# GpSimd adds layer 0's states to x in place and splits from there, in a two-layer residual RNN on one core

## The chip, the core and the metric

The kernel runs on one core of one Trainium2 chip. The metric is the device time of one execution in microseconds. Engines are TensorE (PE, with its weight loads as PEld), VectorE (DVE), ScalarE (ACT), GpSimd (POOL) and SyncE (SP).

## What is computed

Two recurrent layers, each with a residual, over x of shape (2, 2048, 512):

```
def layer(x, h0, Wx, Wh, b):
    xW = einsum('ntd,dh->nth', x, Wx) + b
    h[t] = tanh(h[t-1] @ Wh + xW[t])        # 2048 steps, h[-1] = h0
    return h
x = x + layer(x, cond, L0_Wx, L0_Wh, L0_b)
x = x + layer(x, cond, L1_Wx, L1_Wh, L1_b)
```

All is float32. The batch is 2, both widths are 512.

## The kernel before, in words

x lies on SBUF for the whole kernel as X, with features on partitions: 128 chunks of U = 16 time steps, each chunk 128 partitions x 128 float32 (4 blocks of features, 16 steps, 2 rows of the batch). A chunk has four parts of four steps (PARTS). The work is a pipeline over the two layers: in turn c layer 0 does chunk c while layer 1 does chunk c - 1, their steps alternating.

Matmuls take float16. Every float32 operand is split in two float16 terms, HI (its rounding) and LO (what is left), and TensorE multiplies by both.

**TensorE** does for each chunk and layer a projection (project, L444, 32 matmuls of 64 columns) of the chunk's input by Wx, and then 16 steps (step, L457, 32 matmuls of 32 columns each) by Wh. Its loop over c (L490) is written out in this order: wait for x_ready of layer 1 and for sum_ready of layer 1, project(1) of chunk c - 1, 16 pairs of steps, wait for x_ready of layer 0, project(0) of chunk c + 1. So the two projections stand back to back, layer 0's first, at what is called the boundary between two chunks below. After the loop, project(1) of the last chunk and layer 1's last 16 steps follow.

**VectorE** adds the terms of a step from PSUM (total, L396) and makes the LO term of each state (remainder, L402). **ScalarE** takes the tanh three times: the HI term (L316), the full state in PSUM (L318) and the full state in SBUF, h_chunk (L323), which ends with an increment of h_stored. Before it overwrites a part of h_chunk it waits for h_used of that layer and part.

**GpSimd** prepares the inputs of the projections and adds the states to x, in an order written out by hand in turn(c):

- split_x0(c + 1): the next chunk's split for layer 0, a CAST (L213) and, behind wait_apart on it, a subtraction (L215), which raises x_ready of layer 0.
- fetch_x1(c): a copy of chunk c of X to the fixed buffer x_next (L221).
- split_x1(c, part) for each of the four parts, as soon as layer 0's states of the part are stored: x_next + h_chunk to x_part HI in float16 (L228), the same sum in float32 to x_sum (L230), a wait for both, x_sum - HI to x_part LO (L233), which raises x_ready of layer 1 by four, and a copy of x_sum to chunk c of X (L235), which raises h_used.
- add_states(c - 1, part) for each part: layer 1's states are added to chunk c - 1 of X (L241), which SyncE then stores.

Two ways of waiting are used. pool.wait_ge alone ahead of an operation; and wait_apart(what, value), which is the wait and an increment of a semaphore of its own behind it:

```
def wait_apart(what, value):

    pool.wait_ge(what, value)
    pool.sem_inc(pool_waited, 1)
```

GpSimd's turns 1 to 126 are a loop on the chip (Fori), where the address of a chunk and the numbers waited for come from registers; turns 0, 127 and 128 are written out with constants. On TensorE, chunk c's part 3 is needed by project(1) at the boundary right after step 15 of layer 0 and of layer 1, and the projection of layer 0.

Of the kernel before, what the change touches and what calls it, by code (L numbers as in the profile page):

```python
# [5 lines left out]
def residual_rnn_pair(nc, x_t, cond_t, wx0, wh0, b0, wx1, wh1, b1, out_t):  # L6
# [6 lines left out]
    fp32 = mybir.dt.float32  # L13
    fp16 = mybir.dt.float16
    ALU = mybir.AluOpType
# [3 lines left out]
    P = 128  # L19
    D = wx0.shape[0]  # L20
    M = D // P
    B = cond_t.shape[1] // M
    U = 16
# [3 lines left out]
    HI, LO = 0, 1  # L27
# [5 lines left out]
    PARTS = tuple(slice(u, u + 4) for u in range(0, U, 4))  # L33
# [19 lines left out]
    with ExitStack() as ctx:  # L53
        def sb(name, shape, dt):
            return ctx.enter_context(nc.sbuf_tensor(name, shape, dt))

        def sem(name):
            return ctx.enter_context(nc.semaphore(name))

        def per_layer(make, name, *args):  # L60
            return [make(f"{name}{l}", *args) for l in L]
# [10 lines left out]
        b_part = per_layer(sb, "b_part_", [P, P], fp16)  # L72
        b_select = sb("b_select", [P, M, U, B], fp16)
        x_part = per_layer(sb, "x_part_", [P, M, U, S, B], fp16)
        x_next = sb("x_next", [P, M, U, B], fp32)
        x_sum = sb("x_sum", [P, M, U, B], fp32)
        h_wide = [[sb(f"h_wide_{l}_{odd}", [P, M, NW], fp16) for odd in range(2)] for l in L]
        h_part = [[h[:, :, 0:S * B].rearrange("p m (s b) -> p m s b", s=S) for h in hs] for hs in h_wide]
        h_chunk = per_layer(sb, "h_chunk_", [P, M, U, B], fp32)
# [45 lines left out]
        b_step = sem("b_step")  # L125
        h0_hi = sem("h0_hi")
        x0_hi = sem("x0_hi")
        x1_next = sem("x1_next")
        x1_sums = sem("x1_sums")
        x_ready = per_layer(sem, "x_ready_")  # L130
        proj_done = per_layer(sem, "proj_done_")
# [3 lines left out]
        h_stored = per_layer(sem, "h_stored_")  # L135
        h_ready = [[sem(f"h_ready_{l}_{h}") for h in range(H)] for l in L]
        h_used = [[sem(f"h_used_{l}_{part}") for part in range(len(PARTS))] for l in L]
# [8 lines left out]
        def steps_done(turn, u):  # L146
            return turn * U + (u + 1)
# [8 lines left out]
        def used(l, c, part):  # L156
            return (c + 1 + l) * U + (PARTS[part].start + 1)
# [36 lines left out]
        def _(pool):  # L194
# [8 lines left out]
            def chunk(c):  # L203
                return X[:, bass.ds(c * CW, CW)].rearrange("p (m u b) -> p m u b", m=M, u=U)
# [6 lines that stand above are left out]
            def split_x0(c):  # L211

                nc.gpsimd.tensor_copy(x_part[0][:, :, :, HI, :], chunk(c)).then_inc(x0_hi, 1)  # L213
                wait_apart(x0_hi, c + 1)
                nc.gpsimd.tensor_tensor(x_part[0][:, :, :, LO, :], chunk(c), x_part[0][:, :, :, HI, :],  # L215
                                        ALU.subtract).then_inc(x_ready[0], U)

            def fetch_x1(c):

                wait_apart(h_used[0][-1], used(0, c - 1, len(PARTS) - 1))  # L220
                nc.gpsimd.tensor_copy(x_next[:, :, :, :], chunk(c)).then_inc(x1_next, 1)  # L221
                pool.wait_ge(x1_next, c + 1)

            def split_x1(c, part):
                now = PARTS[part]
                parts_done = c * len(PARTS) + (part + 1)
                pool.wait_ge(h_stored[0], steps_done(c, now.stop - 1))
                nc.gpsimd.tensor_tensor(x_part[1][:, :, now, HI, :], x_next[:, :, now, :], h_chunk[0][:, :, now, :],  # L228
                                        ALU.add).then_inc(x1_sums, 1)
                nc.gpsimd.tensor_tensor(x_sum[:, :, now, :], x_next[:, :, now, :], h_chunk[0][:, :, now, :],  # L230
                                        ALU.add).then_inc(x1_sums, 1)
                pool.wait_ge(x1_sums, 2 * parts_done)
                nc.gpsimd.tensor_tensor(x_part[1][:, :, now, LO, :], x_sum[:, :, now, :], x_part[1][:, :, now, HI, :],  # L233
                                        ALU.subtract).then_inc(x_ready[1], now.stop - now.start)
                nc.gpsimd.tensor_copy(chunk(c)[:, :, now, :], x_sum[:, :, now, :]).then_inc(h_used[0][part], U)  # L235

            def add_states(c, part):
                now = PARTS[part]
                wait_apart(h_stored[1], steps_done(c + 1, now.stop - 1))
                wait_apart(h_used[0][part], used(0, c, part))  # L240
                nc.gpsimd.tensor_tensor(chunk(c)[:, :, now, :], chunk(c)[:, :, now, :], h_chunk[1][:, :, now, :],  # L241
                                        ALU.add).then_inc(h_used[1][part], U)

            def turn(c, split0=True, layer0=True, layer1=True):
                if split0:
                    wait_apart(proj_done[0], c + 1)
                    split_x0(c + 1)
                if layer0:
                    if not isinstance(c, int) or c >= 1:
                        wait_apart(proj_done[1], c)  # L250
                    fetch_x1(c)
                    for part in range(len(PARTS)):
                        split_x1(c, part)
                if layer1:
                    for part in range(len(PARTS)):
                        add_states(c - 1, part)
# [279 lines left out]
```

## Time and profile before

| | before |
|---|---|
| device time, median of 3 runs | 3578.3 us (3577.35 to 3580.61) |
| the profiled execution, its own time | 3578.78 us |
| its span, first to last instruction | 3577.0 us |
| mean granted TensorE clock | 0.996 |
| TensorE busy | 3544.0 us, 99% |
| ScalarE busy | 2755.5 us, 77% |
| VectorE busy | 2461.0 us, 69% |
| GpSimd busy | 700.7 us, 20%, 2957 instructions |

Busy time counts the operations on data; register, branch, semaphore and DMA-issuing instructions are not in it. The span is what the profile shows of one execution; its own time is 1.8 us longer. Matmuls overlap, so that the time between the starts of two of them says more than the duration of one.

### The profile page before, as it was taken

The page shows a single profiled execution, that of the slowest core. Times are in us where ns is not written, and L with a number is a line of the kernel's source. Part 1 is how long each engine was busy: PE and PEld are TensorE (multiplying, and loading weights), DVE is VectorE, ACT ScalarE, POOL GpSimd, SP SyncE. Part 2 cuts the span into 40 slices and gives each one's busy share as a digit, 9 for nine tenths or more (in the row PEclk, how much of TensorE's full clock was granted, in tenths as well). Part 3 has the DMA queues.
Part 4 walks back from the last instruction along what each step waited for, and adds up shares of the span by engine and source line. Part 5 has one row for each costly group of instructions (what it writes and reads, how often), then busy time and mean ns, then how long its engine had stood idle before and what let it go on. Part 6 is the DMA issues. An engine that isn't in the chain of part 4 may idle for free.

```text
span 3577.0 us, 331759 instructions
## 1 busy us (share of the span) xinstructions
PE 3544.0 (99%) x139298; PEld 3538.6 (99%) x139298; DVE 2461.0 (69%) x16425; ACT 2755.5 (77%) x20498; POOL 700.7 (20%) x2957
## 2 busy tenths in 40 slices
PE   7999999999999999999999999999999999999998
PEld 7999999999999999999999999999999999999998
DVE  6666666666666666666666666666666666666665
ACT  6777777777777777777777777777777777777776
POOL 2121112111211122111211121112111211121111
PEclk9999999999999999999999999999999999999998
DMA  3000000000000000000000000000000000000000
GB/s 143 0 0 0 0 0 0 0 0 0 23 0 0 0 0 0 0 0 0 0 23 0 0 0 0 0 0 0 0 0 23 0 0 0 0 12 0 6 3 4
DMA packets 3972, 21.26 MB, mean 6 GB/s; under 512 B 472, under 2 KB 1008, under 8 KB 3312
## 3 DMA queue, kind: packets, MB, share of 16 engines
q1 hardware_dynamic: 3952, 20.99, 1.4%
q8 instruction: 13, 0.21, 0.0%
q14 instruction: 7, 0.06, 0.0%
HBM read 12.60 MB, written 8.39 MB: 6 GB/s over the span
## 4 chain that ended last, share of the span: by engine, by line
PE 99%; DVE 1%; issue 0%; ACT 0%; DMA 0%; POOL 0%; SPq 0%; POOLq 0%; ACTq 0%
PE banks L457 92%; PE banks L444 7%; DVE z_sum L396 0%; DVE h_wide L402 0%; DMA w_f_x<-wx 0%; DVE w_part_h L366 0%; ACT h_wide L316 0%; DVE w_part_x L366 0%; ACT h_banks L318 0%; DVE b_tmp L354 0%; DVE b_rest L359 0%; DVE b_part L357 0%; ACT w_part_x L299 0%; SPq L167 0%; POOLq L53 0%
## 5 line engine op out<-in xcount | busy, mean ns | idle before, releaser
L457 PE MATMUL banks<-h_wide,w_part_h 128*128 128x32 f16 x131072 | 3310.1, 176 | 17.5 <-DVE h_wide L402 13.6
L457 PEld LDWEIGHTS banks<-h_wide,w_part_h 128*128 128x128 f16 x131072 | 3296.5, 96 | 21.5 <-DVE h_wide L402 16.7
L316 ACT ACTIVATE h_wide<-z_sum 128x4 f16<-128x4 f32 x8192 | 1691.5, 206 | 813.7 <-DVE z_sum L396 293.1
L396 DVE TENSOR_REDUCE z_sum<-banks 128x4 f32<-128x24 f32 x8192 | 1494.8, 182 | 953.1 <-PE banks L457 303.3
L402 DVE TENSOR_TENSOR h_wide<-h_banks,h_wide 128x4 f16<-128x4 f32 x8193 | 1288.8, 157 | 155.3 <-ACT h_banks L318 4.1
L318 ACT ACTIVATE h_banks<-z_sum 128x4 f32<-128x4 f32 x8192 | 1297.3, 158 | 0.0
L323 ACT ACTIVATE h_chunk<-z_sum 128x8 f32<-128x8 f32 x4096 | 791.3, 193 | 0.0
L228 POOL TENSOR_TENSOR x_part<-x_next,h_chunk 128x32 f16<-128x32 f32 x512 | 129.2, 252 | 2657.0 <-ACT h_chunk L323 2657.0
L444 PE MATMUL banks<-x_part,w_part_x 128*128 128x64 f16 x8224 | 272.4, 193 | 1.9 <-POOLq L289 1.5
L444 PEld LDWEIGHTS banks<-x_part,w_part_x 128*128 128x128 f16 x8224 | 259.3, 98 | 3.2 <-POOLq L289 1.6
L241 POOL TENSOR_TENSOR X<-X,h_chunk 128x32 f32 (+1 forms) x512 | 128.3, 251 | 79.4 <-ACT h_chunk L323 26.0
L233 POOL TENSOR_TENSOR x_part<-x_sum,x_part 128x32 f16<-128x32 f32 x512 | 128.4, 251 | 74.0
L230 POOL TENSOR_TENSOR x_sum<-x_next,h_chunk 128x32 f32<-128x32 f32 x512 | 128.6, 251 | 0.0
L235 POOL COPY X<-x_sum 128x32 f32 (+1 forms) x512 | 106.9, 209 | 0.1
L215 POOL TENSOR_TENSOR x_part<-X,x_part 128x128 f16<-128x128 f16 (+1 forms) x128 | 58.7, 458 | 23.8 <-POOL x_part L213 23.8
L213 POOL CAST x_part<-X 128x128 f16 (+1 forms) x128 | 37.2, 291 | 37.2 <-issue 31.1
L221 POOL COPY x_next<-X 128x128 f32 (+1 forms) x128 | 37.1, 290 | 1.0 <-PE banks L444 0.9
L436 PE MATMUL banks<-b_select,b_part 128*128 128x128 f16 x2 | 0.6, 278 | 9.7 <-DVE b_part L357 9.7
L436 PEld LDWEIGHTS banks<-b_select,b_part 128*128 128x128 f16 x2 | 0.2, 118 | 9.6 <-issue 9.6
L366 DVE SCALAR_TENSOR_TENSOR w_part_x<-w_f_x,w_part_x 128x512 f16<-128x512 f32 x8 | 5.6, 717 | 3.2 <-ACT w_part_x L299 3.2
L299 ACT ACTIVATE w_part_x<-w_f_x 128x512 f16<-128x512 f32 x8 | 4.7, 617 | 2.3 <-DMA w_f_x<-wx 2.3
L299 ACT ACTIVATE w_part_h<-w_f_h 128x512 f16<-128x512 f32 x8 | 4.8, 618 | 1.5 <-DMA w_f_h<-wh 1.5
(19 smaller groups left out, 15.4 us busy)
## 6 DMA issues: line engine op xcount, KB each, us to landing
X<-x_t SPq DMA_DIRECT2D x1, 8064.0 KB, 27.4
out_t<-X SPq DMA_DIRECT2D x3, 2048.0 KB, 7.5
w_f_x<-wx SPq DMA_DIRECT2D x4, 512.0 KB, 4.5
w_f_h<-wh SPq DMA_DIRECT2D x4, 512.0 KB, 6.0
out_t<-X SPq DMA_DIRECT2D x1, 1024.0 KB, 4.4
out_t<-X SPq DMA_DIRECT2D x1, 512.0 KB, 2.8
out_t<-X SPq DMA_DIRECT2D x1, 256.0 KB, 2.0
X<-x_t SPq DMA_DIRECT2D x1, 128.0 KB, 4.1
```

What stands on the lines that cost most here:

```text
L228: nc.gpsimd.tensor_tensor(x_part[1][:, :, now, HI, :], x_next[:, :, now, :], h_chunk[0][:, :, now, :], ALU.add).then_inc(x1_sums, 1)
L230: nc.gpsimd.tensor_tensor(x_sum[:, :, now, :], x_next[:, :, now, :], h_chunk[0][:, :, now, :], ALU.add).then_inc(x1_sums, 1)
L233: nc.gpsimd.tensor_tensor(x_part[1][:, :, now, LO, :], x_sum[:, :, now, :], x_part[1][:, :, now, HI, :], ALU.subtract).then_inc(x_ready[1] ...
L235: nc.gpsimd.tensor_copy(chunk(c)[:, :, now, :], x_sum[:, :, now, :]).then_inc(h_used[0][part], U)
L241: nc.gpsimd.tensor_tensor(chunk(c)[:, :, now, :], chunk(c)[:, :, now, :], h_chunk[1][:, :, now, :], ALU.add).then_inc(h_used[1][part], U)
L316: nc.scalar.activation(h_part[l][(u + 1) % 2][:, half(h), HI, :], z[:, half(h), :], ACT.Tanh, scale=1.0 / WSCALE)
L318: nc.scalar.activation(h_out(l, h), z[:, half(h), :], ACT.Tanh, scale=1.0 / WSCALE).then_inc(tanh_done[l][h], 1)
L323: nc.scalar.activation(h_chunk[l][:, :, u, :], z[:, :, :], ACT.Tanh, scale=1.0 / WSCALE).then_inc(h_stored[l], 1)
L396: nc.vector.tensor_reduce(z_sum[l][u % 2][:, half(h), :], z_terms(l, h, u), AX.XY, ALU.add).then_inc(sum_ready[l][h], 1)
L402: nc.vector.tensor_tensor(part[:, half(h), LO, :], h_out(l, h), part[:, half(h), HI, :], ALU.subtract).then_inc(h_ready[l][h], 1)
L444: last = nc.tensor.matmul(xw_terms(l)[:, m, :, 0:S, :], w_part["x", l][:, k, w, m * P:(m + 1) * P], x_part[l][:, k, :, :, :], start=(m, k, ...
L457: last = nc.tensor.matmul(banks[:, at:at + NW], w_part["h", l][:, k, w, m * P:(m + 1) * P], h_wide[l][odd][:, k, :], start=(hk, m % MH, k, ...
```

## The change

GpSimd's work on layer 0's states is rewritten. fetch_x1 and the buffers x_next and x_sum are gone. A part now reads its piece of X directly: X + h_chunk to HI (L222 of the changed kernel), then, behind a wait for that operation, X + h_chunk in place to X (L224), then, behind a wait for this one, X - HI to LO (L226). The copy back to X is gone, and h_used is raised by a semaphore instruction of its own. All three waits are wait_apart. The wait between the first and the second operation is new: the second overwrites what the first reads.

```diff
--- before.py
+++ after.py
@@ -72,8 +72,6 @@
         b_part = per_layer(sb, "b_part_", [P, P], fp16)
         b_select = sb("b_select", [P, M, U, B], fp16)
         x_part = per_layer(sb, "x_part_", [P, M, U, S, B], fp16)
-        x_next = sb("x_next", [P, M, U, B], fp32)
-        x_sum = sb("x_sum", [P, M, U, B], fp32)
         h_wide = [[sb(f"h_wide_{l}_{odd}", [P, M, NW], fp16) for odd in range(2)] for l in L]
         h_part = [[h[:, :, 0:S * B].rearrange("p m (s b) -> p m s b", s=S) for h in hs] for hs in h_wide]
         h_chunk = per_layer(sb, "h_chunk_", [P, M, U, B], fp32)
@@ -125,7 +123,6 @@
         b_step = sem("b_step")
         h0_hi = sem("h0_hi")
         x0_hi = sem("x0_hi")
-        x1_next = sem("x1_next")
         x1_sums = sem("x1_sums")
         x_ready = per_layer(sem, "x_ready_")
         proj_done = per_layer(sem, "proj_done_")
@@ -215,24 +212,20 @@
                 nc.gpsimd.tensor_tensor(x_part[0][:, :, :, LO, :], chunk(c), x_part[0][:, :, :, HI, :],
                                         ALU.subtract).then_inc(x_ready[0], U)
 
-            def fetch_x1(c):
-
-                wait_apart(h_used[0][-1], used(0, c - 1, len(PARTS) - 1))
-                nc.gpsimd.tensor_copy(x_next[:, :, :, :], chunk(c)).then_inc(x1_next, 1)
-                pool.wait_ge(x1_next, c + 1)
-
             def split_x1(c, part):
                 now = PARTS[part]
                 parts_done = c * len(PARTS) + (part + 1)
-                pool.wait_ge(h_stored[0], steps_done(c, now.stop - 1))
-                nc.gpsimd.tensor_tensor(x_part[1][:, :, now, HI, :], x_next[:, :, now, :], h_chunk[0][:, :, now, :],
-                                        ALU.add).then_inc(x1_sums, 1)
-                nc.gpsimd.tensor_tensor(x_sum[:, :, now, :], x_next[:, :, now, :], h_chunk[0][:, :, now, :],
-                                        ALU.add).then_inc(x1_sums, 1)
-                pool.wait_ge(x1_sums, 2 * parts_done)
-                nc.gpsimd.tensor_tensor(x_part[1][:, :, now, LO, :], x_sum[:, :, now, :], x_part[1][:, :, now, HI, :],
+                x = chunk(c)[:, :, now, :]
+                hi = x_part[1][:, :, now, HI, :]
+                h = h_chunk[0][:, :, now, :]
+                wait_apart(h_stored[0], steps_done(c, now.stop - 1))
+                nc.gpsimd.tensor_tensor(hi, x, h, ALU.add).then_inc(x1_sums, 1)
+                wait_apart(x1_sums, 2 * parts_done - 1)
+                nc.gpsimd.tensor_tensor(x, x, h, ALU.add).then_inc(x1_sums, 1)
+                wait_apart(x1_sums, 2 * parts_done)
+                nc.gpsimd.tensor_tensor(x_part[1][:, :, now, LO, :], x, hi,
                                         ALU.subtract).then_inc(x_ready[1], now.stop - now.start)
-                nc.gpsimd.tensor_copy(chunk(c)[:, :, now, :], x_sum[:, :, now, :]).then_inc(h_used[0][part], U)
+                pool.sem_inc(h_used[0][part], U)
 
             def add_states(c, part):
                 now = PARTS[part]
@@ -248,7 +241,6 @@
                 if layer0:
                     if not isinstance(c, int) or c >= 1:
                         wait_apart(proj_done[1], c)
-                    fetch_x1(c)
                     for part in range(len(PARTS)):
                         split_x1(c, part)
                 if layer1:
```

The order of GpSimd's instructions shows it in the body of its loop, at the last part of a chunk. REGISTER_ALU and ISA are register work (of numbers waited for and of addresses); "waits" names a semaphore that is waited for ahead of the row. Before (x_part is layer 1's, h_chunk layer 0's; on L241 h_chunk is layer 1's):

```order
L227 REGISTER_ALU
L228 TENSOR_TENSOR x_part<-x_next,h_chunk 128x4x4x2 [waits h_stored_0]
L230 TENSOR_TENSOR x_sum<-x_next,h_chunk 128x4x8
L232 ISA
L233 TENSOR_TENSOR x_part<-x_sum,x_part 128x4x4x2 [waits x1_sums]
L235 ISA
L235 COPY X<-x_sum 128x4x8
L208 REGISTER_ALU [waits h_stored_1]
```

The same place in the changed kernel:

```order
L205 REGISTER_ALU
L222 ISA [waits h_stored_0]
L222 TENSOR_TENSOR x_part<-X,h_chunk 128x4x4x2
L205 ISA
L224 TENSOR_TENSOR X<-X,h_chunk 128x4x8 [waits x1_sums]
L226 TENSOR_TENSOR x_part<-X,x_part 128x4x4x2 [waits x1_sums]
L205 REGISTER_ALU [waits h_stored_1]
```

The register work for the first addition's address now stands behind the wait for the state, and between the first and the second addition there is a wait; the copy is gone. In the turns that are written out with constants there is no register work. There a part in the changed kernel is:

```order
L222 TENSOR_TENSOR x_part<-X,h_chunk 128x4x4x2 [waits h_stored_0]
L224 TENSOR_TENSOR X<-X,h_chunk 128x4x8 [waits x1_sums]
L226 TENSOR_TENSOR x_part<-X,x_part 128x4x4x2 [waits x1_sums]
```

The waits are the same as in the loop, with nothing between them and the operations. The instructions of the other engines are the same as before.

## Rows read from the trace of the kernel before

**Rows 1.** The page: busy times, and the start of the chain of waits.
```profile
PE 3544.0 (99%) x139298; PEld 3538.6 (99%) x139298; DVE 2461.0 (69%) x16425; ACT 2755.5 (77%) x20498; POOL 700.7 (20%) x2957
...
PE 99%; DVE 1%; issue 0%; ACT 0%; DMA 0%; POOL 0%; SPq 0%; POOLq 0%; ACTq 0%
PE banks L457 92%; PE banks L444 7%; DVE z_sum L396 0%; DVE h_wide L402 0%; DMA w_f_x<-wx 0%; DVE w_part_h L366 0%; ACT h_wide L316 0%; DVE w_part_x L366 0%; ACT h_banks L318 0%; DVE b_tmp L354 0%; DVE b_rest L359 0%; DVE b_part L357 0%; ACT w_part_x L299 0%; SPq L167 0%; POOLq L53 0%
```

**Rows 2.** The chain in order of time: start us, us, what.
```profile
1007.63 1.95 PE banks L444 x64
...
1009.59 25.63 PE banks L457 x1024
1037.17 25.63 PE banks L457 x1024
```

**Rows 3.** Timeline at one boundary: start us, us, engine, line, operation, count, idle.
```profile
1007.29 0.19 ACT L323 ACTIVATE h_chunk<-z_sum 128x8 f32<-128x8 f32 x1
...
1007.49 2.09 PE L444 MATMUL banks<-x_part,w_part_x 128*128 128x64 f16 x64
1007.57 0.25 POOL L228 TENSOR_TENSOR x_part<-x_next,h_chunk 128x32 f16<-128x32 f32 x1 [5.39 <-ACT h_chunk L323]
...
1007.77 0.25 POOL L230 TENSOR_TENSOR x_sum<-x_next,h_chunk 128x32 f32<-128x32 f32 x1
...
1008.17 0.25 POOL L233 TENSOR_TENSOR x_part<-x_sum,x_part 128x32 f16<-128x32 f32 x1
1008.36 0.21 POOL L235 COPY X<-x_sum 128x32 f32 x1
1008.69 1.31 POOL L241 TENSOR_TENSOR X<-X,h_chunk 128x32 f32 x4
```

**Rows 4.** The same boundary in narrow windows: matmuls and weight loads.
```profile
1008.16 0.37 PE L444 MATMUL banks<-x_part,w_part_x 128*128 128x64 f16 x7
...
1008.39 0.38 PE L444 MATMUL banks<-x_part,w_part_x 128*128 128x64 f16 x5
...
1008.47 0.99 PEld L444 LDWEIGHTS banks<-x_part,w_part_x 128*128 128x128 f16 x32
```

**Rows 5.** Two later boundaries: GpSimd's remainder and the weight load behind it.
```profile
1697.75 0.25 POOL L233 TENSOR_TENSOR x_part<-x_sum,x_part 128x32 f16<-128x32 f32 x1
...
1698.05 0.10 PEld L444 LDWEIGHTS banks<-x_part,w_part_x 128*128 128x128 f16 x1
...
3518.45 0.25 POOL L233 TENSOR_TENSOR x_part<-x_sum,x_part 128x32 f16<-128x32 f32 x1
...
3518.75 0.12 PEld L444 LDWEIGHTS banks<-x_part,w_part_x 128*128 128x128 f16 x2
```

**Rows 6.** Groups by form: count, busy us, mean ns, idle us before.
```profile
L230 POOL TENSOR_TENSOR x_sum<-x_next,h_chunk 128x32 f32<-128x32 f32 x512 | 128.6, 251 | 0.0
L233 POOL TENSOR_TENSOR x_part<-x_sum,x_part 128x32 f16<-128x32 f32 x512 | 128.4, 251 | 74.0
L241 POOL TENSOR_TENSOR X<-X,h_chunk 128x32 f32 x504 | 126.4, 251 | 53.4
...
L215 POOL TENSOR_TENSOR x_part<-X,x_part 128x128 f16<-128x128 f16 x126 | 57.5, 456 | 23.4 <-POOL x_part L213 23.4
L221 POOL COPY x_next<-X 128x128 f32 x126 | 36.5, 290 | 0.9 <-PE banks L444 0.9
L213 POOL CAST x_part<-X 128x128 f16 x126 | 36.5, 290 | 31.6 <-issue 31.1 <-PE banks L444 0.6
```

**Rows 7.** Timeline of GpSimd after the boundary, up to the next chunk's first part.
```profile
1010.25 0.29 POOL L213 CAST x_part<-X 128x128 f16 x1 [0.25 <-issue]
1010.72 0.45 POOL L215 TENSOR_TENSOR x_part<-X,x_part 128x128 f16<-128x128 f16 x1 [0.18 <-POOL x_part L213]
1011.12 0.29 POOL L221 COPY x_next<-X 128x128 f32 x1
1015.91 0.25 POOL L228 TENSOR_TENSOR x_part<-x_next,h_chunk 128x32 f16<-128x32 f32 x1 [4.50 <-ACT h_chunk L323]
1016.12 0.25 POOL L230 TENSOR_TENSOR x_sum<-x_next,h_chunk 128x32 f32<-128x32 f32 x1
```

**Rows 8.** Timeline of GpSimd in the last chunk of layer 0.
```profile
3546.03 0.25 POOL L233 TENSOR_TENSOR x_part<-x_sum,x_part 128x32 f16<-128x32 f32 x1
3546.23 0.21 POOL L235 COPY X<-x_sum 128x32 f32<-128x32 f32 x1
3546.39 0.87 POOL L241 TENSOR_TENSOR X<-X,h_chunk 128x32 f32<-128x32 f32 x4
```

**Rows 9.** Timeline in the tail: the last state of a part and its add.
```profile
3555.61 0.20 ACT L323 ACTIVATE h_chunk<-z_sum 128x8 f32<-128x8 f32 x1
...
3556.07 0.25 POOL L241 TENSOR_TENSOR X<-X,h_chunk 128x32 f32<-128x32 f32 x1 [8.81 <-ACT h_chunk L323]
```

**Rows 10.** Timeline of the first boundary, outside the loops.
```profile
40.20 0.25 POOL L233 TENSOR_TENSOR x_part<-x_sum,x_part 128x32 f16<-128x32 f32 x1
...
40.86 0.13 PEld L436 LDWEIGHTS banks<-b_select,b_part 128*128 128x128 f16 x1
...
40.91 0.13 PEld L444 LDWEIGHTS banks<-x_part,w_part_x 128*128 128x128 f16 x1
```

**Rows 11.** TensorE's one wait for GpSimd, at the last chunk.
```profile
3547.03 2.90 PE L444 MATMUL banks<-x_part,w_part_x 128*128 128x64 f16 x64 [1.53 <-POOLq L289]
```

**Rows 12.** Windows of TensorE: stretch, us, busy (instructions), granted clock, DMA.
```profile
2000.00:3000.00 1000.00, 1000.00 (x39437) 1.00 0.01 2
3547.00:3548.00 1.00, 0.97 (x32) 0.95 0.00 0
3548.00:3549.00 1.00, 1.00 (x23) 0.50 0.23 66
3549.00:3550.00 1.00, 1.00 (x27) 0.50 0.00 0
3550.00:3551.00 1.00, 0.79 (x30) 0.50 0.00 0
3551.00:3553.00 2.00, 1.27 (x44) 0.92 0.03 8
```

## The prediction

> **What bounds the kernel now.** I read the engine totals and the chain of waits first, then the chain in order of time, then the timeline at one chunk boundary. TensorE is busy in 99% of the span and makes 99% of the chain, GpSimd is busy in 20% [rows 1]. In order of time the chain repeats every 27.58 us: 1,024 recurrent matmuls in 25.63 us and the 64 matmuls of the two projections in 1.95 us [rows 2]. So removed GpSimd work is worth nothing by itself; the question is whether GpSimd stands in front of TensorE anywhere. It does at one place. Layer 1's projection of a chunk needs x_part of all four parts, and the last part needs the state of step 15, which comes just before the boundary.
>
> The timeline there shows a relay without slack [rows 3]. ScalarE's h_chunk ends at 1007.29 + 0.19 = 1007.48. GpSimd's three operations start at 1007.57, 1007.77 and 1008.17, and the third, which raises x_ready of layer 1, ends at 1008.17 + 0.25 = 1008.42. TensorE meanwhile does layer 0's projection from 1007.49. The matmuls of this projection are (0.37 - 0.19) / 6 = 0.03 apart; the five that follow from 1008.39 take 0.38 - 0.19 = 0.19 from first start to last, where four steps of 0.03 would be 0.12. That is a hole of 0.07 us behind the matmul of 1008.39, and the first weight load of layer 1's projection starts at 1008.47, 0.05 after GpSimd's end [rows 4]. At 1698.05 the weight load again stands 0.05 after GpSimd's end (1697.75 + 0.25), and at 3518.75 too (3518.45 + 0.25 = 3518.70) [rows 5]. TensorE already waits for GpSimd there; whatever the relay gains in length, TensorE loses. GpSimd's loop makes 126 such turns (the forms with x126, and 504 adds at four a turn) [rows 6].
>
> **The change, part by part.**
>
> The removed copies. COPY to x_next (0.29 us a chunk) comes after layer 0's split, some 4.5 us before its first reader; the write-back COPY (0.21) starts after the third operation has started, at 1008.36 [rows 3, 6, 7]. Neither is in the relay: zero. Where the cover goes (nothing else of GpSimd's work moves forward to TensorE), still zero. The read of X instead of x_next costs nothing in the operation: the add that reads and writes X takes 0.251 like those from fixed places [rows 6].
>
> The first add of a part. Before, its wait for the state is in the operation itself and its address is fixed: 1007.57 - 1007.48 = 0.09. Now the order shows a separate wait and then register work (the address of the chunk) between the state and the add. The same separate wait stands between layer 0's CAST and its subtraction: 23.4 / 126 = 0.186 idle [rows 6]. Register work: an add of layer 1's states in the loop comes every (1.31 - 0.25) / 3 = 0.353, in the last chunk with numbers known ahead every (0.87 - 0.25) / 3 = 0.207; two register instructions for 0.146, 0.073 each [rows 3, 8]. So 0.186 + 0.073 - 0.09 = +0.169. From below: the register work costs nothing, 0.186 - 0.09 = +0.096. From above: in the last chunk an add starts 0.26 after the state with two separate waits (3556.07 - 3555.61 - 0.20) [rows 9]; 0.26 + 0.073 - 0.09 = +0.243. I take the middle, as CAST's wait is the nearest in form.
>
> The sum behind the first add. Before, it starts 0.21 after it, overlapped (1015.91 to 1016.12) [rows 7]. Now it waits for its end: 0.251 + 0.186 - 0.21 = +0.227. From below with the plain wait's gap, 74.0 / 512 = 0.145 [rows 6]: +0.186. This is the added wait; behind it on GpSimd stand only the part's own sum and remainder, layer 1's adds and the next chunk's split, all with microseconds to spare, but TensorE stands behind the remainder.
>
> The remainder behind the sum. The wait was there already with 0.145 of gap; now it is the separate one: 0.186 - 0.145 = +0.041, from below 0.
>
> The mark h_used, formerly on the copy, now by itself after the subtraction is issued: ScalarE asks for it when that part of h_chunk is written again, 12 or more steps later: zero.
>
> Sum a boundary: 0.169 + 0.227 + 0.041 = 0.437 us; from 0.096 + 0.186 = 0.282 to 0.243 + 0.227 + 0.041 = 0.511. Times 126: 55.1 us, from 35.5 to 64.4. The same relay in parts 0 to 2 of a chunk ends microseconds ahead of need: zero.
>
> On the duration the Trainium skill would say otherwise: "GPSIMD Engine Reference", section 3.1, measures a GpSimd add of 2,048 elements at 4497 ns; in proportion 32 elements are 70 ns, an estimate by that page, which would leave of the second term 0.07 + 0.186 - 0.21 = 0.05 and of the sum 0.26 a boundary, 33 us. The rows decide: 0.251 for 32 elements and 0.456 for 128 [rows 6], so a fixed part of some 0.18 that does not shrink.
>
> The three other boundaries. The first one stands outside the loop: GpSimd's remainder ends at 40.20 + 0.25 = 40.45 and the first weight load of the projection comes at 40.91, behind one of the bias at 40.86 [rows 10]; without register work the relay there grows by 0.096 + 0.227 + 0.041 = 0.36, to 40.81 and 40.86 with the handover: zero. Chunk 127's split is not at a boundary's edge, but TensorE waits for GpSimd once there, 1.53 us for the mark behind the last adds [rows 11]: 0.36 more of relay less one copy in the queue (0.20): +0.2 us. Start and tail have no such relay: zero.
>
> The profiled execution took 3578.78 us (span 3577.0 and 1.8 around it): 3578.8 + 55.1 + 0.2 = 3634.1. The median of the runs is 0.5 lower, so I forecast 3633.6. By the bounds: 3578.3 + 35.7 = 3614 and 3578.3 + 64.6 = 3643.
>
> **The rivals.**
>
> 1. The relay gets shorter, faster than before. With the waits in instructions of their own GpSimd could have each operation at hand the moment it is released, and the whole would be 0.09 + 3 x 0.251 = 0.84 and two gaps, against 0.94 now. It decides where the two gaps together are under 0.10 us; where they are under 0.03, the hole of 0.07 closes: 126 x 0.07 = 8.8 us, 3569.5. Against it: no gap of a released GpSimd operation in the rows is under 0.145 [rows 6]. Chance 0.02.
>
> 2. TensorE's hole is its own: the branch of its loop and the wait for sum_ready stand at the same place, and GpSimd's end 0.05 earlier would be chance. The relay would then have slack, and no change (3578) comes where it covers 0.44. Against it: 0.05 at three boundaries as far apart as 1008, 1698 and 3518, and the longer relay passes any slack that a hole of 0.07 allows. Chance 0.02.
>
> 3. Clock falls. After TensorE's one long idle stretch of 1.53 us, with the full 2.4 GHz before it, the granted clock stood at 0.50, which is the 1.2 GHz level, from 3548 to 3551 [rows 11, 12]. If a stall of 0.5 did that at each boundary: in those 3 us 23 + 27 + 30 = 80 matmuls ran, against 39,437 / 1000 x 3 = 118 at full clock [rows 12]; 38 matmuls are 0.97 us a boundary, at most 122 us more: up to 3756. The Trainium skill, "TensorE: Matmul & The Clock Gate", Part 1, has the gate at one of two levels by how busy TensorE has recently been. For it: the fall came after an idle wait. Against it: TensorE stays busy for over 27 of 28 us, the stall is a third of that one, and in 3551 to 3553 the clock was back at 0.92 with TensorE busy for only 1.27 of 2 us [rows 12]. Chance 0.04.
>
> 4. By the page's proportion only, or with half of the operations' cost hidden: 3611. Chance 0.02.
>
> 5. Longer gaps: every in-loop wait drags both register instructions behind it, 0.26 + 0.146 - 0.09 = 0.316 for the first add and 0.584 a boundary: 126 x 0.584 = 73.6, 3652. Chance 0.04.
>
> That the change doesn't do what it says is excluded: the order shows three operations a part, the wait between the two adds, and no copy.
>
> **How the numbers follow.** The forecast's mechanism, between its bounds, has 0.86; the rivals 0.02, 0.02, 0.04, 0.02 and 0.04. The range is the forecast's bounds, 3614 to 3643, which leaves out 0.14. About 0.2% (7 us) is what a measurement of this kernel can tell from no change. Faster 0.02, same 0.02, slower 0.96.
>
> **What the changed profile would show.** Of part 3 at each boundary: the state to first add 0.26, first add to sum 0.44 from start to start instead of 0.21, sum to remainder 0.44 instead of 0.40, the remainder's end some 1.37 us after the state instead of 0.94; the weight load 0.05 behind it; a chunk in 28.02 us instead of 27.58; TensorE still at 25.63 for a chunk's steps; granted clock near 1.00 up to the last boundary. VectorE's and ScalarE's operations unchanged. I am wrong if the chunk's period stays at 27.58, if the first add starts under 0.15 after the state, or if the steps between boundaries lengthen.

## The result, and the profile after

| | before | changed |
|---|---|---|
| device time, median | 3578.3 us | 3634.05 us (3632.32 to 3634.44) |
| ratio to before | 1 | 1.0155, 95% interval 1.0144 to 1.0166 |
| span of the profiled execution | 3577.0 us | 3632.3 us |
| GpSimd busy | 700.7 us | 613.9 us, 2317 instructions |
| mean granted TensorE clock | 0.996 | 0.997 |

The kernel became 55.8 us slower while GpSimd works 87 us less. The page of the changed kernel answers to [rows 1]; its last row is the group of the projections' matmuls.

```profile
PE 3557.1 (98%) x139298; PEld 3537.8 (97%) x139298; DVE 2455.7 (68%) x16425; ACT 2755.4 (76%) x20498; POOL 613.9 (17%) x2317
...
PE 92%; POOL 3%; issue 2%; ACT 2%; DVE 1%; POOLq 1%; DMA 0%; SPq 0%; ACTq 0%
...
L436 PE MATMUL banks<-x_part,w_part_x 128*128 128x64 f16 x8224 | 285.6, 194 | 44.1 <-POOL x_part L226 41.8
```

TensorE was 99% of the chain and GpSimd nothing; now GpSimd holds 3%, with "issue" 2% around it, and the projections' matmuls stand idle for 41.8 us behind L226, the remainder. At the boundary, as in [rows 3]:

```profile
1022.56 0.19 ACT L315 ACTIVATE h_chunk<-z_sum 128x8 f32<-128x8 f32 x1
...
1022.76 1.09 PE L436 MATMUL banks<-x_part,w_part_x 128*128 128x64 f16 x32
...
1023.01 0.25 POOL L222 TENSOR_TENSOR x_part<-X,h_chunk 128x32 f16<-128x32 f32 x1 [5.28 <-ACT h_chunk L315]
...
1023.45 0.25 POOL L224 TENSOR_TENSOR X<-X,h_chunk 128x32 f32 x1 [0.19 <-POOL x_part L222]
1023.88 0.25 POOL L226 TENSOR_TENSOR x_part<-X,x_part 128x32 f16<-128x32 f16 x1 [0.18 <-POOL X L224]
1024.18 0.81 PEld L436 LDWEIGHTS banks<-x_part,w_part_x 128*128 128x128 f16 x26 [0.45 <-POOL x_part L226]
```

The state ends at 1022.56 + 0.19 = 1022.75. The first addition starts 0.26 later (0.09 before), the sum 0.44 behind it (0.20), the remainder 0.43 behind the sum (0.40) and ends at 1024.13, 1.38 after the state (0.94 before); the weight load of layer 1's projection follows at 1024.18, again 0.05 behind. Layer 0's projection began at 1022.76 and is long done. The totals of the waits:

```profile
POOL X L224 <- POOL x_part L222: 95.5, 512, 0.2
POOL x_part L226 <- POOL X L224: 91.7, 512, 0.2
PEld banks L436 <- POOL x_part L226: 56.9, 127, 0.5
```

The idle shares of matmuls and weight loads differ since a modelled end of one operation covers a part of the gap; the period is the surer measure. Layer 1's projection starts at 1052.20 in the next chunk, 1024.18 + 28.02, and that matches the forecast of 28.02 against 27.58 before. The chunk's 1,024 recurrent matmuls are as long as ever (25.79 us here, to the end of the last one; the 25.63 of [rows 2] runs only to the start of the next matmul):

```profile
1052.20 1.11 PE L436 MATMUL banks<-x_part,w_part_x 128*128 128x64 f16 x32 [0.33 <-POOL x_part L226]
1053.15 25.79 PE L449 MATMUL banks<-h_wide,w_part_h 128*128 128x32 f16 x1024
```

126 x (28.02 - 27.58) = 55.4 us, and the spans differ by 55.3.

The first boundary, outside the loops, as in [rows 10], with its state and first addition:

```profile
38.97 0.19 ACT L315 ACTIVATE h_chunk<-z_sum 128x8 f32<-128x8 f32 x1
...
39.70 0.25 POOL L222 TENSOR_TENSOR x_part<-X,h_chunk 128x32 f16<-128x32 f32 x1 [6.27 <-ACT h_chunk L315]
...
40.56 0.25 POOL L226 TENSOR_TENSOR x_part<-X,x_part 128x32 f16<-128x32 f32 x1 [0.18 <-POOL X L224]
40.86 0.45 PEld L436 LDWEIGHTS banks<-x_part,w_part_x 128*128 128x128 f16 x8 [0.23 <-POOL x_part L226]
```

The same state and addition before:

```profile
39.32 0.19 ACT L323 ACTIVATE h_chunk<-z_sum 128x8 f32<-128x8 f32 x1
...
39.59 0.25 POOL L228 TENSOR_TENSOR x_part<-x_next,h_chunk 128x32 f16<-128x32 f32 x1 [6.56 <-ACT h_chunk L323]
```

The remainder ends at 40.81 and the weight load comes at 40.86, where it was 40.91 before. These are the times that were forecast, but not for the reason given: the state that the relay starts from ended 0.35 earlier than before (39.16 for 39.51), and behind the state the weight load stands at 1.70 instead of 1.40. So TensorE lost 0.30 us there, hidden by a start-up that happened to run ahead. The first addition starts 0.54 behind the state (0.08 before) although no register work stands there; why is open.

The last wait, as in [rows 11, 12], with the remainder and the adds ahead of it and windows of the granted clock behind it:

```profile
3601.62 0.25 POOL L226 TENSOR_TENSOR x_part<-X,x_part 128x32 f16<-128x32 f32 x1 [0.18 <-POOL X L224]
3601.93 0.94 POOL L234 TENSOR_TENSOR X<-X,h_chunk 128x32 f32<-128x32 f32 x4
...
3602.66 0.52 PE L436 MATMUL banks<-x_part,w_part_x 128*128 128x64 f16 x12 [1.93 <-POOLq L281]
...
2000.00:3000.00 1000.00, 988.06 (x38826) 1.00 0.01 2
3604.00:3605.00 1.00, 1.00 (x23) 0.50 0.02 4
```

It grew from 1.53 to 1.93 us, and the clock fell behind it to its lower level, as before. Up to there it stood at 1.00, through all boundaries.

### The profile page after: what moved, and what is told of

Read it like the earlier page. It is cut to its first block, busy times and chain, and to the rows that moved or that the text cites. A ratio compares the mean times of both kernels' runs of the same rounds, so it can differ in the third digit from the quotient of the medians.

```text
span 3632.3 us, 332525 instructions
## 1 busy us (share of the span) xinstructions
PE 3557.1 (98%) x139298; PEld 3537.8 (97%) x139298; DVE 2455.7 (68%) x16425; ACT 2755.4 (76%) x20498; POOL 613.9 (17%) x2317
## 4 chain that ended last, share of the span: by engine, by line
PE 92%; POOL 3%; issue 2%; ACT 2%; DVE 1%; POOLq 1%; DMA 0%; SPq 0%; ACTq 0%
PE banks L449 88%; PE banks L436 4%; POOL X L224 1%; POOL x_part L226 1%; POOL x_part L222 1%; DVE z_sum L388 1%; ACT h_wide L308 1%; ACT h_chunk L315 0%; ACT h_banks L310 0%; POOLq L206 0%; POOLq L205 0%; POOLq L222 0%; DVE h_wide L394 0%; DMA w_f_h<-wh 0%; DVE w_part_h L358 0%
## 5 line engine op out<-in xcount | busy, mean ns | idle before, releaser
L222 POOL TENSOR_TENSOR x_part<-X,h_chunk 128x32 f16<-128x32 f32 x512 | 128.9, 252 | 2667.8 <-ACT h_chunk L315 2667.8
L436 PE MATMUL banks<-x_part,w_part_x 128*128 128x64 f16 x8224 | 285.6, 194 | 44.1 <-POOL x_part L226 41.8
L234 POOL TENSOR_TENSOR X<-X,h_chunk 128x32 f32 (+1 forms) x512 | 128.0, 250 | 99.7 <-issue 27.6
L224 POOL TENSOR_TENSOR X<-X,h_chunk 128x32 f32 (+1 forms) x512 | 128.3, 251 | 95.5 <-POOL x_part L222 95.5
L226 POOL TENSOR_TENSOR x_part<-X,x_part 128x32 f16<-128x32 f16 (+1 forms) x512 | 128.7, 251 | 91.7 <-POOL X L224 91.7
```

Source lines behind the costliest of these rows:

```text
L222: nc.gpsimd.tensor_tensor(hi, x, h, ALU.add).then_inc(x1_sums, 1)
L224: nc.gpsimd.tensor_tensor(x, x, h, ALU.add).then_inc(x1_sums, 1)
L226: nc.gpsimd.tensor_tensor(x_part[1][:, :, now, LO, :], x, hi, ALU.subtract).then_inc(x_ready[1], now.stop - now.start)
L436: last = nc.tensor.matmul(xw_terms(l)[:, m, :, 0:S, :], w_part["x", l][:, k, w, m * P:(m + 1) * P], x_part[l][:, k, :, :, :], start=(m, k, ...
```

## The experiments

The theory: TensorE loses at each of 126 boundaries what the last part's relay (state, first addition, sum, remainder, x_ready) gains in length, in three separate sizes. The rivals: the waits, increments or in-place traffic cost wherever they stand; the wait between the additions is all; the clock falls. All times are medians. The runs were made in three groups, each with runs of before of its own: 3579.13 us for the wait between the additions alone, no x_next, the last part as before and the short last part in the kernel before; 3578.81 for the separate wait alone, three more links and the first turn of TensorE's loop with and without the short part; 3579.96 for the other three.

### The wait between the additions alone

In split_x1 of the kernel before, behind the first addition:

```diff
+                wait_apart(x1_sums, 2 * parts_done - 1)
```

> The kernel before with one thing of the change: a separate wait between the first and the second addition of a part; x_next, x_sum and both copies stay. Relay theory (TensorE loses at each of 126 boundaries what the last part's relay gains in length): the start of the second addition moves from 0.21 to 0.44 us behind the first, +0.23 a boundary, 126 x 0.23 = 29 us, 3607 us; the first addition stays 0.08 behind the state. Rival (the in-place sum and the reads of X are what costs, by traffic or by addresses, in every part): x is not touched here, so at most a few us, 3578 to 3582.

Measured: 3606.59 us, ratio 1.0079 (1.0063 to 1.0094), +27.5 us. State, first addition, sum and remainder at a boundary:

```profile
1014.58 0.19 ACT L324 ACTIVATE h_chunk<-z_sum 128x8 f32<-128x8 f32 x1
...
1014.85 0.25 POOL L228 TENSOR_TENSOR x_part<-x_next,h_chunk 128x32 f16<-128x32 f32 x1 [5.16 <-ACT h_chunk L324]
...
1015.28 0.25 POOL L231 TENSOR_TENSOR x_sum<-x_next,h_chunk 128x32 f32<-128x32 f32 x1 [0.18 <-POOL x_part L228]
...
1015.68 0.25 POOL L234 TENSOR_TENSOR x_part<-x_sum,x_part 128x32 f16<-128x32 f32 x1
```

The first addition is 0.08 behind the state as before, the sum 0.43 behind it instead of 0.21, the remainder 0.40 behind the sum. X is written only by the copy, so nothing of this is in-place traffic: half of the loss is this wait.

### No x_next, the sum still apart

In split_x1 and turn of the kernel before:

```diff
-                pool.wait_ge(h_stored[0], steps_done(c, now.stop - 1))
+                wait_apart(h_stored[0], steps_done(c, now.stop - 1))
-                nc.gpsimd.tensor_tensor(x_part[1][:, :, now, HI, :], x_next[:, :, now, :], h_chunk[0][:, :, now, :],
+                nc.gpsimd.tensor_tensor(x_part[1][:, :, now, HI, :], chunk(c)[:, :, now, :], h_chunk[0][:, :, now, :],
...
-                nc.gpsimd.tensor_tensor(x_sum[:, :, now, :], x_next[:, :, now, :], h_chunk[0][:, :, now, :],
+                nc.gpsimd.tensor_tensor(x_sum[:, :, now, :], chunk(c)[:, :, now, :], h_chunk[0][:, :, now, :],
...
-                    fetch_x1(c)
```

> The kernel before without x_next: both additions read the chunk of X, with the separate wait and the address work ahead of the first; the sum still goes to x_sum, without a wait between the additions, and is copied back. Relay theory: only the first gap grows, from 0.08 to 0.255, +0.175 a boundary and +22 us, 3600 us; the two additions stay 0.21 apart. Rival (the wait between the additions is all that costs): 3578 us. Rival of the in-place traffic: no in-place write here, but all reads from X, so some part of 56 us without a change of the gaps.

Measured: 3600.89 us, ratio 1.0062 (1.0046 to 1.0077), +21.8 us.

The state, whose row starts at 1014.08 and lasts 0.19, and the first two operations:

```profile
1014.08 0.19 ACT L314 ACTIVATE h_chunk<-z_sum 128x8 f32<-128x8 f32 x1
...
1014.53 0.25 POOL L220 TENSOR_TENSOR x_part<-X,h_chunk 128x32 f16<-128x32 f32 x1 [5.38 <-ACT h_chunk L314]
...
1014.74 0.25 POOL L222 TENSOR_TENSOR x_sum<-X,h_chunk 128x32 f32<-128x32 f32 x1
```

The first addition starts 0.26 behind the state, and the sum follows by 0.21 as before. With the run above this makes 49.3 of 55.8 us. The third size, the separate wait ahead of the remainder (0.43 for 0.40 at the boundary), had no run of its own; by those rows it would be 126 x 0.03, some 4 us.

### The separate wait ahead of the first addition alone

In split_x1 of the kernel before:

```diff
-                pool.wait_ge(h_stored[0], steps_done(c, now.stop - 1))
+                wait_apart(h_stored[0], steps_done(c, now.stop - 1))
```

> The kernel before with one thing: the wait for the state ahead of the first addition is the separate one (a wait and an increment), as in the changed kernel, but the addition still reads the fixed buffer, so no address work stands behind the wait. Relay theory with the sum's sizes: the first addition starts 0.18 instead of 0.08 behind the state, 0.10 a boundary, 12 us, 3591 us; then 0.07 of the 0.176 that the kernel without x_next showed is address work. Rival: the address work is all of it, 3579 us; or the separate wait is all of it, 3601 us.

Measured: 3592.72 us, ratio 1.0038 (1.0024 to 1.0051), +13.9 us.

```profile
1010.71 0.19 ACT L323 ACTIVATE h_chunk<-z_sum 128x8 f32<-128x8 f32 x1
...
1011.08 0.25 POOL L228 TENSOR_TENSOR x_part<-x_next,h_chunk 128x32 f16<-128x32 f32 x1 [5.38 <-ACT h_chunk L323]
```

The addition starts 0.18 behind the state. So of the 0.17 to 0.18 that the relay gains ahead of the first addition, 0.10 is the separate wait. The other 0.07 to 0.08 is the difference to the run without x_next, where the address work stands behind the wait.

### The last part as before, the other three changed

In split_x1 of the changed kernel, with x_next, x_sum and fetch_x1 back at one part's size:

```diff
+                if part == len(PARTS) - 1:
+                    pool.wait_ge(h_stored[0], steps_done(c, now.stop - 1))
+                    nc.gpsimd.tensor_tensor(x_part[1][:, :, now, HI, :], x_next[:, :, :, :], h_chunk[0][:, :, now, :],
+                                            ALU.add).then_inc(x1_sums, 1)
...
+                    nc.gpsimd.tensor_copy(chunk(c)[:, :, now, :], x_sum[:, :, :, :]).then_inc(h_used[0][part], U)
+                    return
```

> The changed kernel, where only the last part of each chunk is done as before (x_next and x_sum of one part's size, the copy back, the overlapping additions); parts 0 to 2 keep the in-place form. Relay theory: parts 0 to 2 end microseconds ahead of need, so the time is that of before, 3578 us within 3. Rival (separate waits, semaphore increments and in-place traffic cost wherever they stand): three of four parts keep them, 3/4 of 56 us, 3620 us.

Measured: 3580.26 us, ratio 1.0003 (0.9994 to 1.0012). The chain in order of time:

```profile
1009.61 25.63 PE banks L470 x1024
1035.24 1.96 PE banks L457 x64
```

The period is 25.63 + 1.96 = 27.59 us. Three of four parts keep every wait and the in-place sum and cost nothing: the loss sits in the last part alone.

### A short last part, in both kernels

```diff
-    PARTS = tuple(slice(u, u + 4) for u in range(0, U, 4))
+    PARTS = (slice(0, 4), slice(4, 9), slice(9, 14), slice(14, 16))
```

In the kernel before:

> The kernel before with the parts 4, 5, 5 and 2 steps long, so that the last part's three operations work on 16 elements instead of 32: by 0.251 for 32 and 0.456 for 128 elements some 0.22 each, and the relay about 0.1 us shorter. Theory A (the hole of 0.07 us that TensorE has at each boundary is GpSimd's alone): it closes, 126 x 0.07 = 9 us, 3569.5 us. Theory B (behind the GpSimd signal stands TensorE's own loop branch and its wait for sum_ready, with next to no slack between the two): the weight load moves by 0.01 or so, 3577 us, no measurable change.

Measured: 3578.56 us, ratio 0.9999 (0.999 to 1.0008): no difference.

```profile
1004.20 0.19 ACT L323 ACTIVATE h_chunk<-z_sum 128x8 f32<-128x8 f32 x1
...
1005.01 0.22 POOL L233 TENSOR_TENSOR x_part<-x_sum,x_part 128x16 f16<-128x16 f32 x1
...
1005.37 0.10 PEld L444 LDWEIGHTS banks<-x_part,w_part_x 128*128 128x128 f16 x1
```

The last row is the weight load of layer 1's projection. The remainder ends at 1005.23, 0.84 behind the state, but the weight load comes at 1005.37, 0.14 later and 0.98 behind the state, where it was at 0.99 before. So GpSimd, 0.09 to 0.10 us earlier, isn't what TensorE waits for there: nearly all of the hole of 0.07 in [rows 4] would be there without it, held by TensorE's own instructions between the two projections, and GpSimd's signal came within 0.01 of them. The trace of the kernel before has these instructions: TensorE's branch (L490) and its wait for sum_ready (L493), each with its duration in ns and its start, and VectorE's sum that raises sum_ready:

```profile
L490 PEldq COMPARE_BRANCH  x1: 214/214/214, 1008.0 to 1008.0; - x1
...
L493 PEldq EVENT_SEMAPHORE  x1: 51/51/51, 1008.4 to 1008.4; - x1
...
1007.67 0.18 DVE L396 TENSOR_REDUCE z_sum<-banks 128x4 f32<-128x24 f32 x1
```

To the hundredth, the branch runs from 1008.02 to 1008.23, register work follows to 1008.33, and the wait for sum_ready ends at 1008.44; the weight load starts 0.04 behind it, and with the short last part 0.03 behind it (1005.34 to 1005.37). What it waits for was long there, as VectorE's sum ended at 1007.85. So it is the way through these instructions that takes the time, not sum_ready. In the changed kernel:

> The changed kernel with parts of 4, 5, 5 and 2 steps. The short last part made each of the three operations 0.03 us shorter in the kernel before and gained nothing there, since TensorE's own branch stood 0.01 us in front. Relay theory: in the changed kernel GpSimd alone holds TensorE, so the 0.083 a boundary are gained in full, 10.5 us, 3624 us. Rival (the relay is not what TensorE waits for, or its length is fixed by waits alone): 3634 us.

Measured: 3622.47 us, ratio to before 1.0117 (1.01 to 1.0133); 42.5 us over its own runs of before, where the change had 55.8: 13 us less, or 11.6 by the times of the two kernels themselves (3634.05 - 3622.47); forecast 10.5.

```profile
1019.06 0.22 POOL L222 TENSOR_TENSOR x_part<-X,h_chunk 128x16 f16<-128x16 f32 x1 [2.01 <-ACT h_chunk L315]
1019.47 0.22 POOL L224 TENSOR_TENSOR X<-X,h_chunk 128x16 f32 x1 [0.19 <-POOL x_part L222]
1019.87 0.22 POOL L226 TENSOR_TENSOR x_part<-X,x_part 128x16 f16<-128x16 f16 x1 [0.18 <-POOL X L224]
...
PEld banks L436 <- POOL x_part L226: 42.7, 126, 0.4
```

The same edit that gave nothing now gives what it takes from the relay, since here GpSimd alone is last.

### Three more links

In split_x1 of the kernel before, the first addition is repeated three times, each behind a wait:

```diff
+                wait_apart(x1_sums, 5 * parts_done - 4)
+                nc.gpsimd.tensor_tensor(x_part[1][:, :, now, HI, :], x_next[:, :, now, :], h_chunk[0][:, :, now, :],
+                                        ALU.add).then_inc(x1_sums, 1)
...
```

> The kernel before, where the first addition of every part is done four times, each behind a separate wait for the one before: three more links of 0.43 us in the relay, 1.29 us a boundary. Relay theory: TensorE loses all of it, the chunk's period is 27.58 + 1.29 = 28.87 us and the time 3579 + 126 x 1.29 = 3742 us. Rival (the granted clock falls after idle stretches of this length, as it did after the 1.53 us near the end): the granted clock is at its lower level behind a part of the boundaries, up to 0.97 us each, between 3742 and 3864 us.

Measured: 3743.25 us, ratio 1.046 (1.0444 to 1.0476), +164.4 us; expected +163. The wait of TensorE, and a window with the granted clock behind the busy time:

```profile
PE banks L453 <- POOL x_part L242: 149.2, 127, 1.2
...
1000.00:2000.00 1000.00, 959.90 (x37730) 1.00 0.01 2
```

TensorE loses all of it, and the clock stays at its full level (2.4 GHz) with a wait of up to 1.2 us in every chunk. The rival of the clock is out for waits of this length at the boundaries.

### TensorE's loop turned

The short last part showed a second holder of the hole. To move the loop's branch away from between the projections I put the projections into the middle of the body, with the sixteen pairs written out as two times eight:

```diff
-            with nc.Fori(1, C, engines=(mybir.EngineType.PE,)) as c:
+            with nc.Fori(1, C - 1, engines=(mybir.EngineType.PE,)) as c:
+                half_way = pe.snap(c * U + V)
+                pairs(half_way)
...
+                project(0)
...
+                project(1)
+                pe.reg_mov(end, half_way + V)
+                begin = pe.snap(end)
+                pairs(begin)
```

> The kernel before with TensorE's loop turned: the two projections stand in the middle of the loop's body between two times eight pairs of steps, so that no branch stands between them; the operations and their order are the same. Theory C (two things end within 0.01 us of each other at the boundary, TensorE's loop branch with its waits and GpSimd's signal, and each alone keeps the hole of 0.07): moving the branch alone changes the time by 0.01 a boundary at most, 3577 to 3579 us, and the weight load stands 0.05 behind GpSimd's third operation. Rival (the branch alone made the hole): 3570 us. If the branch costs time at its new place: above 3579.

Measured: 4475.91 us, ratio 1.2499 (1.2482 to 1.2516). With the short last part as well:

> The turned TensorE loop together with the short last part of two steps, in the kernel before. Theory C: with both out of the way the hole closes, 126 x 0.07 = 9 us, 3570 us; the period of a chunk is 27.51 instead of 27.58. Rival (something third keeps the hole, as the wait for sum_ready or the first weight load itself): 3577 to 3579 us.

Measured: 4478.48 us, ratio 1.2508 (1.2491 to 1.2525). Neither theory had anything of this size. The page's clock line and instruction queue, and TensorE's waits:

```profile
PEclk8989998999989999899988999899999999999898
...
q8 instruction: 1276, 20.91, 1.9%
...
PE banks L457 <- issue: 694.8, 644, 4.3
```

The queue that loads instructions moved 20.91 MB in 1,276 packets, where the kernel before has 0.21 MB in 13, some ten packets for each of the 126 turns, and TensorE stood idle for 694.8 us, with no release in the profile that would end these waits. The body holds 1,088 matmuls where it held 576, each with its weight load: 2,176 instructions against 1,152. The Trainium skill ("Runtime: NRT & Kernel Launch", Instruction fetch mechanics) gives TensorE's instruction memory as 2,048 instructions; the trace agrees, with no reloads at 1,152 and reloads at 2,176. The granted clock was at 0.92 on the mean from 1000 to 2000, so the 897 us are these waits and a clock that was down for a part of the time; what each is worth wasn't taken apart. These two runs say nothing on the hole.

The turn without more code keeps the inner loop of the pairs:

```diff
-            with nc.Fori(1, C, engines=(mybir.EngineType.PE,)) as c:
+            with nc.Fori(2, C, engines=(mybir.EngineType.PE,)) as c:
...
+                project(0)
...
+                project(1)
+                sixteen(begin)
```

> The kernel before with TensorE's loop turned another way, with the inner loop kept and no more code in the loop: the body is now projection 0, projection 1, sixteen pairs of steps, so that the branch stands ahead of layer 0's projection and none between the projections. Theory C (branch with its waits and GpSimd's signal end within 0.01 us of each other): GpSimd still ends 0.93 behind the state and the weight load stands 0.05 behind it, so the hole between the projections stays at 0.06 to 0.07; the time is 3579 us, or more by what the branch costs at its new place, at most 0.07 to 0.1 a boundary (3588 us). Rival (the size of the code in the loop did not matter in the turned loop before, the turn itself did): 4470 us again.

Measured: 3618.7 us, ratio 1.0106 (1.0089 to 1.0123). With the short last part:

> The same loop and the short last part of two steps. Theory C: both holders of the hole between the projections are out of the way, it closes, and the time is 0.06 to 0.07 a boundary under that of the turned loop alone, 8 us; if the branch is covered by the steps' matmuls at its new place, 3570 us, else the hole has only moved ahead of layer 0's projection and the sum is 3579 us. Rival (something third keeps the hole): same time as with the loop turned alone.

Measured: 3618.25 us, ratio 1.0105 (1.0089 to 1.0122). The chain in order of time of the first of the two, TensorE's branch, and GpSimd's remainder:

```profile
1020.50 0.25 issue
1020.76 2.04 PE banks L444 x64
1022.80 25.63 PE banks L457 x1024
...
L501 PEldq COMPARE_BRANCH  x1: 214/214/214, 1020.3 to 1020.3; - x1
...
1021.04 0.25 POOL L233 TENSOR_TENSOR x_part<-x_sum,x_part 128x32 f16<-128x32 f32 x1
```

The expectation was off in both its parts. The branch and its register work now stand bare ahead of layer 0's projection, with 0.25 us of "issue" in every chunk: the projection starts 0.41 behind the state (1020.76 for 1020.35), where it stood 0.01 behind it [rows 3]. The period grew by 0.31 us (38.7 / 126), more than the 0.07 to 0.1 that I had allowed, and that with the hole closed: some 0.38 to 0.40 for the branch. And the two projections run through in 2.04 us from first start to last end, where they took 2.09 [rows 3]. The first weight load of layer 1's projection follows the one ahead of it by 0.03, where it was 0.11. Both waits, for x_ready and for sum_ready, still stand between the projections; only the branch with its register work went. With the short last part's run, where GpSimd alone was moved and the hole stayed, this shows the branch as the holder. The second holder, by its 0.01, can't be seen here, as GpSimd's remainder (end 1021.29) is early when TensorE starts the projections later; so the short last part on top changes nothing (3618.25 for 3618.7).

At the old place the branch starts at 1008.02, when TensorE still has 0.35 us of layer 0's weight loads ahead of it (the last starts at 1008.37), and most of it is covered. At the new one it comes right behind the branch of the inner loop and starts at 1020.28, 0.02 ahead of the last weight load of the steps, so that next to nothing covers it. The place it had is the better one. The size of the code was what made 4476.

## Why the prediction was right, and where it missed

The time (3633.6 against 3634.05), its sign and its mechanism held. By the steps:

- **The place.** TensorE waits behind the remainder of the last part, at 126 boundaries; apart from the first boundary and the one wait at the last chunk, nothing else of GpSimd's is waited for. The kernel with the old last part shows it.
- **The three sizes**, forecast 0.169, 0.227 and 0.041 a boundary. Measured at the boundary of the changed kernel 0.17 (0.26 for 0.09), 0.23 to 0.24 (0.44 for 0.20 to 0.21) and 0.03 to 0.04 (0.43 for 0.40); singly, +21.8 us for the first and +27.5 for the second, 0.173 and 0.218 by 126. Each price came from a row with the same kind of wait: the gap between CAST and subtraction for the separate wait, the spacing of layer 1's adds for the register work. The split of the first, 0.096 and 0.073, came out at 0.10 and 0.07 to 0.08.
- **Taking the copies away** gave nothing, as forecast, though it took 87 us off GpSimd's time: with the old last part most of the copies are gone and the time is that of before.
- **The duration by the page's proportion** ("GPSIMD Engine Reference", section 3.1, in the Trainium skill) was an estimate of 70 ns for 32 elements. Measured 0.251 for 32 in both kernels and 0.22 for 16. From 32 to 128 elements [rows 6] the slope is (456 - 251) / 96 = 2.1 ns an element, close to what the page's figure gives for one (4497 / 2048 = 2.2, an estimate); the fixed part of about 0.18 us is what the proportion leaves out. The rows were the right choice.
- **"TensorE already waits for GpSimd there"** was true of the kernel before by 0.01 us only, and the hole of 0.07 that I read as GpSimd's was TensorE's own: without GpSimd's signal the weight load would come 0.98 behind the state, with it at 0.99, and with the branch elsewhere the hole closed. The forecast survived since the signal was, by that 0.01, the last: there was no slack in front of it, and the whole added length came through. That the two ended so close is luck of this kernel, and the prediction had not seen it. Rival 2's observation of the branch was right and its consequence was not; the wait for sum_ready, which it named beside it, was met 0.6 us earlier. Rival 1's gain of 8.8 us did not exist either: a shorter relay leaves the hole.
- **The first boundary** was forecast at no loss, and lost 0.3 us behind its state. The relay there grew from 0.94 to 1.65, not by 0.36, as the first addition came 0.54 behind the state; the absolute times fitted by luck.
- **The last wait** was forecast to grow by 0.2 and grew by 0.4 us. The relay's part held: the state ends at 3545.35 and the remainder at 3546.28 before [rows 8], 0.93 behind it, and 1.28 behind it now (3600.59 and 3601.87). The term that was mis-sized is the copy taken away, put at -0.20: the copy overlapped the remainder, and without it the adds start 0.06 behind the remainder's end instead of 0.11, a gain of 0.05. And the four adds took 0.94 in place of 0.87.
- **The clock** stayed up, also with more than twice the stall.

What stays open: whether the copy-free form can be had at no loss. The relay of before (waits inside the operations, fixed addresses, overlapping additions) for the last part and the new form for the others is level with before, 1.0003, with buffers of one part instead of four. No version was measurably faster than the kernel before. Open are also the late first addition at the first boundary and the third size by itself.

## What to carry to other kernels

Count the links between the last producer and the first waiter, not the operations: here a copy fewer and a wait more in each part made the kernel 1.6% slower. Half of that came from one wait, which turned two overlapping operations (0.21 from start to start) into two that follow each other (0.44); most of the rest from a wait and an address moved into the path. Before in-place work replaces a buffer, ask whether the buffer was what let two readers and a writer overlap, and whether a fixed address kept register work out of the path behind a wait; a loop on the chip adds 0.07 us there. And where a gap stands beside a signal, shorten the signal by an experiment before calling it the holder: two things that end within 0.01 us of each other look like one.

## What the runs showed of the hardware that was not expected

- A wait of GpSimd that stands apart (a wait and an increment) costs 0.10 us more ahead of an operation than one inside it: 0.18 against 0.08 behind the state.
- A TensorE loop of 2,176 instructions reloaded its code in every turn (1,276 packets), and the kernel took 897 us more, a quarter of its time; the loop of 1,152 did not (13 packets).
- The loop's branch with its register work costs 0.07 us between two projections, where queued weight loads cover most of it, and some 0.38 to 0.40 us ahead of them, right behind another branch.
- From the end of GpSimd's remainder to TensorE's weight load it is 0.05 us at the boundaries where GpSimd is last.
- Waits of up to 1.2 us in every chunk of 28.9 us left the granted clock at 1.00; one wait of 1.53 or 1.93 us near the end was followed by 0.50. In the loop that reloads its code, with waits of up to 4.3 us, the mean was 0.92. What tells them apart was not tried.
